# Gathers without an index bound: absent sources read some row of the table instead of being skipped

**Trace summary.** How to read it: one execution, slowest core, us unless ns; L and a number is a source line. 1 busy time by engine, 2 the same in 40 slices (tenths; PEclk the granted TensorE clock), 3 DMA queues, 4 the chain that set the end, 5 groups by cost and what they waited for, 6 DMA issues and landing times. The chain is left out here.

```text
span 9332.0 us, 77454 instructions
## 1 busy us (share of the span) xinstructions
PE 5706.7 (61%) x19953; PEld 3078.5 (33%) x19953; DVE 5329.1 (57%) x14589; ACT 3223.6 (35%) x5537; POOL 6368.2 (68%) x6274
## 2 busy tenths in 40 slices
PE   6656565665669956464646300498997986710397
PEld 5623232332335423232323100143333653400264
DVE  4235454544546566665656578644458975520596
ACT  0034343443423334342424201243444763300254
POOL 7777777777777577777777777775770007767477
PEclk7578787878879978787877655699998998855698
DMA  6764332332369823232323222222333542222353
GB/s 163 125 147 123 102 102 87 105 101 87 104 168 261 234 92 102 82 101 89 101 86 99 82 77 80 68 73 70 80 81 121 190 147 75 78 51 54 97 174 120
DMA packets 1086302, 1021.92 MB, mean 110 GB/s; under 512 B 653551, under 2 KB 709245, under 8 KB 1073313
## 3 DMA queue, kind: packets, MB, share of 16 engines
q1 hardware_dynamic: 847422, 884.62, 30.5%
q0 software_dynamic: 200480, 130.29, 7.4%
q10 hardware_dynamic: 37955, 2.05, 0.4%
HBM read 494.44 MB, written 599.31 MB: 117 GB/s over the span
## 5 line engine op out<-in xcount | busy, mean ns | idle before, releaser
L815 POOL DMA_INDIRECT gathered<-u,place_of_source x1564 | 1640.2, 1049 | 512.7 <-issue 475.3
L815 POOL DMA_INDIRECT gathered<-hop,place_of_source x1564 | 1606.6, 1027 | 506.9 <-issue 475.4
L848 DVE TENSOR_TENSOR weighted<-gathered,bank 128x512 f32<-128x512 f32 (+1 forms) x490 | 335.7, 685 | 1394.3 <-DMA gathered<-hop,place_of_source 681.4
L862 DVE SCALAR_TENSOR_TENSOR sums<-sums,same_as_before,weighted 128x64 f32<-128x64 f32 x3510 | 985.7, 281 | 96.2 <-DVE weighted L848 40.7
L814 POOL DMA_INDIRECT gathered<-x,row_of_source x782 | 765.2, 978 | 305.9 <-issue 232.3
L875 DVE SCALAR_TENSOR_TENSOR first_node_sum<-sums,ends_first,first_node_sum 128x64 f32<-128x64 f32 x2786 | 776.2, 279 | 7.0 <-DVE sums L862 5.9
L531 PE MATMUL bank<-dense_tmp,mean 128*128 128x512 f32 x980 | 530.3, 657 | 79.6 <-ACT dense_tmp L540 78.2
L2699 POOL DMA_INDIRECT out_dram<-lane_out,node_to_write x392 | 395.8, 1010 | 216.2 <-issue 116.4
L815 POOL DMA_INDIRECT gathered<-y,place_of_source x391 | 405.8, 1038 | 187.0 <-issue 118.8
L836 PE MATMUL bank<-sums,goes_on_into 128*128 128x64 f32 x22 | 7.3, 434 | 854.1 <-DVE sums L862 854.1
L531 PE MATMUL bank<-dense_a,center 128*128 128x512 f32 x588 | 419.6, 828 | 158.8 <-DVE dense_a L555 107.1
(11 more groups left out here) (533 smaller groups left out, 14366.4 us busy)
## 6 DMA issues: line engine op xcount, KB each, us to landing
head_sums<-head_sums SPq DMA_DIRECT2D x98, 1024.0 KB, 4.7
y<-conv_out SPq DMA_DIRECT2D x294, 256.0 KB
conv_out<-y SPq DMA_DIRECT2D x245, 256.0 KB, 3.2
hop<-sums SPq DMA_DIRECT2D x196, 256.0 KB, 2.1
turned<-rows_turned SPq DMA_DIRECT2D x196, 256.0 KB, 2.7
cat<-turned SPq DMA_DIRECT2D x196, 256.0 KB
u<-conv_out SPq DMA_DIRECT2D x196, 256.0 KB, 2.0
lane_raw<-x SPq DMA_DIRECT2D x196, 256.0 KB, 3.7
```

The source lines that it names most:

```text
L815: return e.indirect_dma_start(out=into, out_offset=None, in_=tab, in_offset=at, bounds_check=top, oob_is_err=False)
L848: e.tensor_tensor(weighted[g % 2][:, 0:n, :], st.rows_of(g), over(st.weight[:, cols], D), ALU.mult).then_inc(st.weighed.handle, 1)
L862: e.scalar_tensor_tensor(s[:, k, :], b, go[:, t:t + 1], m[:, k, :], ALU.mult, ALU.add).then_inc(st.summed.handle, 1)
```

**Timings so far.**

| | us |
|---|---|
| median of 3 runs (9333.66 to 9336.35) | 9334.75 |
| the profiled execution | 9333.71 |
| its span, first to last instruction | 9332.0 |
| POOL busy | 6368.2 (68%) |
| PE busy | 5706.7 (61%) |
| DVE busy | 5329.1 (57%) |
| ACT busy | 3223.6 (35%) |

**Computes.**

```python
def _tag_conv(x, row, col, norm, W, b):
    out = x @ W[0]
    h = x
    for k in range(1, K + 1):          # K = 5
        msg = h[row] * norm[:, None]
        h = jax.ops.segment_sum(msg, col, num_segments=N_NODES)
        out = out + h @ W[k]
    return out + b

h = jax.nn.leaky_relu(_tag_conv(x, row, col, norm, W0, b0), negative_slope=0.01)
h = jax.nn.leaky_relu(_tag_conv(h, row, col, norm, W1, b1), negative_slope=0.01)
```

**Change tried.** The bound is taken from the gather of `x` and from all stages that read at `found`. For that every index must be in range:

- SP loads the destinations a second time, into `found` (cleared first), before it loads them into `dsti`; the gather of `x` reads `found`. Edges that don't exist read row 0.
- In the table of places an absent node gets `ABSENT` plus a row number that depends on the node, 512 * block + partition, which takes three instructions on 128x784 elements where one stood.
- In hop 1 `found` receives the place with the bit of `ABSENT` masked off (a TENSOR_SCALAR in place of a COPY), and one more instruction, a CAST, puts the unmasked place in `d`, where a single copy after the hop stood before.

```diff
     def feed_vector(e, st, g, wd=None, numbered=None):
         if st.placed:
-            e.tensor_copy(found[:, cols], ring[g % RING][:, 0:n, 0].bitcast(I32))
+            e.tensor_scalar(found[:, cols], ring[g % RING][:, 0:n, 0].bitcast(I32), ABSENT - 1, None, ALU.bitwise_and)
+            e.tensor_copy(numbered[:, cols], ring[g % RING][:, 0:n, 0].bitcast(I32))
...
-                hops.append(Stage(hop[k - 1], RP - 1, found, norm, "hop", into=hop[k]))
-            top = Stage(hop[HOPS - 1], RP - 1, found, norm, "top")
+                hops.append(Stage(hop[k - 1], None, found, norm, "hop", into=hop[k]))
+            top = Stage(hop[HOPS - 1], None, found, norm, "top")
...
-            ups = [Stage(utab[k + 1], RP - 1, found, norm, "up", k) for k in range(HOPS - 1, -1, -1)]
+            ups = [Stage(utab[k + 1], None, found, norm, "up", k) for k in range(HOPS - 1, -1, -1)]
...
-                e.wait_ge(*dst_in(48))
-                last_row = e.to_reg(N - 1)
+                e.wait_ge(*taken(48))
...
-                        gather(e, x, dsti[:, t:t + 1], flat(ring[i])[:, k * D:(k + 1) * D], last_row).then_inc(xc_got[i].handle, 16)
+                        gather(e, x, found[:, t:t + 1], flat(ring[i])[:, k * D:(k + 1) * D], None).then_inc(xc_got[i].handle, 16)
...
-                e.tensor_scalar(absent, table[:, :, :, 0], 0.0, float(ABSENT + 1), ALU.is_equal, ALU.mult).then_inc(tv.handle, 1)
+                e.tensor_scalar(some_row, step_row[:, 0:DB].rearrange("p (j a) -> p j a", a=1).to_broadcast([P, DB, K8]),
+                                float(RP // DB // P * P), icol[:, 0:1], ALU.mult, ALU.add).then_inc(tv.handle, 1)
                 e.wait_ge(*tv(5))
+                e.tensor_scalar(some_row, some_row, float(ABSENT + 1), None, ALU.add).then_inc(tv.handle, 1)
+                e.wait_ge(*tv(6))
+                e.scalar_tensor_tensor(absent, table[:, :, :, 0], 0.0, some_row, ALU.is_equal, ALU.mult).then_inc(tv.handle, 1)
...
+                    e.dma_start(found[0:FULL, 0:T], whole(dst)).then_inc(taken.handle, 16)
+                    e.dma_start(found[FULL:P, 0:REST], rest(dst)).then_inc(taken.handle, 16)
+                    e.dma_start(found[0:P, T:C], col(dst[0:(P - 1) * T + 1:T])).then_inc(taken.handle, 16)
                     e.dma_start(dsti[0:FULL, 0:T], whole(dst)).then_inc(dst_in.handle, 16)
...
+                    e.memset(found[:], 0)
                     e.memset(dsti[:], NO_NODE)
...
-                            e.tensor_copy(d[:, 0:T], found[:, 0:T])
```

More of the change, by code:

```diff
@@ L836, in carry_tensor, with feed_vector @@
         e.matmul(carried_b, link[:], s[:, K8 - 2, :], start=True, stop=True).then_inc(st.carried.handle, 1)
-    def feed_vector(e, st, g, wd=None):
+    def feed_vector(e, st, g, wd=None, numbered=None):
         n, c0 = tiles(g), g * K8
@@ L1105, in main @@
             it, ia, counted_ = sem("index_tensor", 3), sem("index_scalar", 1), sem("index_counted", 4)
+            taken = sem("rows_to_take", 16 * 3)
             dst_in, rest_in, tile_in = sem("dst_loaded", 16 * 3), sem("edges_loaded", 16 * 5), sem("edges_loaded", 16 * 6)
             planes_out, planes_in = sem("rows_stored0", 16 * 4), sem("rows_stored1", 16 * 4)
-            sel_, tv = sem("index_vector", 2), sem("index_vector", 6)
+            sel_, tv = sem("index_vector", 2), sem("index_vector", 8)
             stepped, expanded = sem("index_tensor", 1), sem("index_tensor", 1)
@@ L1353, in table_vector @@
                 absent = one_hot[0].rearrange("p s q -> p (s q)")[:, 0:DB * K8].rearrange("p (j k) -> p j k", k=K8)
-                e.tensor_scalar(absent, table[:, :, :, 0], 0.0, float(ABSENT + 1), ALU.is_equal, ALU.mult).then_inc(tv.handle, 1)
+                some_row = one_hot[0].rearrange("p s q -> p (s q)")[:, DB * K8:2 * DB * K8].rearrange("p (j k) -> p j k", k=K8)
+                e.tensor_scalar(some_row, step_row[:, 0:DB].rearrange("p (j a) -> p j a", a=1).to_broadcast([P, DB, K8]),
+                                float(RP // DB // P * P), icol[:, 0:1], ALU.mult, ALU.add).then_inc(tv.handle, 1)
                 e.wait_ge(*tv(5))
+                e.tensor_scalar(some_row, some_row, float(ABSENT + 1), None, ALU.add).then_inc(tv.handle, 1)
+                e.wait_ge(*tv(6))
+                e.scalar_tensor_tensor(absent, table[:, :, :, 0], 0.0, some_row, ALU.is_equal, ALU.mult).then_inc(tv.handle, 1)
+                e.wait_ge(*tv(7))
                 e.scalar_tensor_tensor(table[:, :, :, 0].bitcast(I32), table[:, :, :, 0], -1.0, absent, ALU.add, ALU.add
@@ L1359, in table_store @@
             def table_store(e, blocks):
-                e.wait_ge(*tv(6))
+                e.wait_ge(*tv(8))
                 for b in blocks:
@@ L1913, in _ @@
                             slot = FREE + n * NG + g
-                            feed_vector(e, st, g, wd)
+                            feed_vector(e, st, g, wd, d)
                             e.wait_ge(*st.stored[g % 3](16 * (g // 3)))
```

**Effect.** Run time went down by 1.6%.

| | us |
|---|---|
| median after, 4 runs (9171.45 to 9194.61) | 9182.40 |
| median before, 4 runs (9323.56 to 9336.35) | 9334.20 |
| ratio, with its 95% interval | 0.984 (0.9823 to 0.9857) |
| the profiled execution after | 9190.57 |
| its span | 9188.8 |

The change is faster by 1.6%, and the forecast of 9185 is 3 us from the median. The two profiled executions differ by 9333.71 - 9190.57 = 143 us, 9 us less than the medians.

What follows compares the result with a forecast made beforehand. POOL's gathers were taken to bound eight of the nine stages reading at `found`. The profiled 9333.71 us less 160 plus 10.4 for the start gave 9184, and 9185 with the median 1.04 above that execution; range 9170 to 9222.

Steps and rivals of the forecast that it cites:

- What bounds the kernel: Of nine stages reading at `found`, POOL's gather issue bounds eight: hops 2 to 4 and the five `ups`, not `top`.
- 53 ns a gather: On POOL, a gather without a bound takes 944 ns instead of 997, whatever the table; bounds 45 and 53 ns.
- 160 us for the eight stages: Saving in hops 2 to 4 and the five `ups`: seven stages at 20.7 us and one at 15.
- Its own sign for a forecast that is too low: In the profile after: `top` above 600 us, or gather means above 1000 ns beside medians of 944.
- The last of the `ups`: Final `ups` stage: DVE's slack is tight, so 15 us saved instead of 20.7, bounds 9 and 20.7.
- `top`, 0: Stage `top`: PE is busy throughout at 11.44 us per group, so faster gathers gain 0; the stage stays 594 us.
- the ring: In `top`, six group buffers that a faster POOL fills by running ahead, after which it waits.
- the 20 to 25 us: In `top`, the worst-case part of 49 us added DMA engine time that doesn't fit; a rival priced 24 us, chance 0.22.
- Hop 1, 0: Hop 1: gathers had no bound; DVE's 9 us of added work is hidden under its waits, so 0.
- The start, 10.4: Before hop 1: added SP loads 8.2 us, memset 0.4 and DVE's table 1.8 delay hop 1; bounds 5 and 12.
- Delays of single gathers: Rival: delays in hops 2 to 4 and the `u` stages grow with rows fetched, 226 us more, 9411 us; chance 0.04.
- The whole, 9185: Whole kernel: forecast median of 9185 us, chance 0.62; chance of being faster 0.92.

Runs made afterwards that it cites:

- the kernel with more traffic: Changed kernel plus one load of 256 KB per group in `top`, in rows of 256 B, into a buffer nobody reads there: 9217.23 us, ratio 0.986.
- The run with one input: Changed kernel whose DVE add in the first four `ups` takes a PSUM bank instead of `y` from SBUF: 9154.73 us, ratio 0.9806.

**Why the prediction was right.**

**What bounds the kernel.** Right. Where POOL issues back to back the stages shrank, and `top` didn't.

**53 ns a gather.** Right in each part. The medians fell from 997 to 944, and putting the bound back with all rows fetched brought the 997 back. That the price doesn't depend on the rows was argued from two tables and is now shown.

**160 us for the eight stages.** Too much by 15: 57.5 + 72.5 + 15.0 = 145.0. The median stands for 8 x 391 x 0.053 = 166 us on POOL, but the means fell by only 47 ns a gather, so that the time above the medians grew from 127 to 147 us over the eight stages. The forecast's lower bound was 45 ns for that reason, and the eight stages lie inside it. Its own sign for a forecast that is too low, a mean above 1000 ns beside a median of 944, came in `u` with 1002.

The last of the `ups` gave 15.0 of the forecast 15. DVE's waits for gathers in the whole stage, from its first gather to the next stage's, before and after:

```profile
DVE weighted L848 <- DMA gathered<-u,place_of_source: 43.3, 46, 14.3
```

```profile
DVE weighted L849 <- DMA gathered<-u,place_of_source: 29.4, 22, 13.4
```

The longest one is that for the first group; without it 29.0 became some 16 us. So DVE's slack shrank by 14 us, and for 27 of the 49 groups it didn't wait, where before it was 3. But POOL still issued without waiting for anyone. From its first gather to its last it took 17.1 us less, which is 3.6 short of the 20.7 since more time went into late gathers, and what lies behind the last gather grew by 2.0 us. Of the 5.7 us that the forecast took off for DVE, at most 2.0 are thus DVE's; that the two parts add up to it is luck.

**`top`, 0.** Right, with -0.5 us; PE covers the stage. POOL hardly waited inside it (2.4 us for DVE), though, where the forecast had it stand once the ring is full: it was done earlier and stood behind the stage, 94.23 us instead of 68.24. Whether the DMA engines were near their end is open, as the kernel with more traffic ran into SP's queue too. GpSimd's queue took 12.5% of the engines in hop 2 and 12.0% in `top` (2611 to 3100), where I had 15 from the earlier trace rows, and the shares go past 1, to 1.05, before PE waits for anything. Those two are what the 20 to 25 us overlooked.

The forecast set the Trainium skill's "DMA: Bandwidth & Descriptors", section Specifications, a limit of about 358 GB/s per core, against the busy shares. The changed kernel agrees with that limit: it moved 278 GB/s at no cost, where by the shares it should have been late by 20 to 25 us. The kernel with more traffic was late at 284 GB/s, below the limit, but with SP issuing all the time, so it doesn't speak against it.

**Hop 1, 0.** Right: 507.9 instead of 508.7.

**The start, 10.4.** Right in its chain, and in its size as far as can be told. DVE's first work moved by 9.4 us to 47.63, and the blocks that wait for the table by 10.2. Hop 1 followed by 9.1 in the two traces; but five other traces with this start, that with the bound among them, had it 15 to 20 us later than the one trace before, beyond the forecast's bound of 12. The medians of 10 and 13 runs give 9.0, with an interval of 1 to 19.

**Delays of single gathers.** The rival is refuted, since the rows have no part in the delays. But delays are where the missing 15 us went: the time above the medians grew by 20 us, and for one instruction it is shown that DVE causes part of them. The Trainium skill's "SBUF — State Buffer", section "Who interferes with whom", says that DVE instructions with two SBUF inputs contend with GpSimd's reads, and infers that they leave descriptor writing alone. The run with one input agrees with the first half: with the second SBUF input gone, gathers beside the add came late 24 times instead of 85. What in an indirect DMA is held up isn't shown; it may be the reading of its indices. It doesn't fit a reading by which `tensor_tensor` never delays a gather. The CAST and the TENSOR_SCALAR that hop 1 got left the mean of its gathers where it was, 973 ns after 974.

**Not foreseen.** 5.8 us behind the convolution, mostly in the pair stage, whose code didn't change. The nine kernels that share this code took 3372.6 to 3382.3 us from there to the end in their traces, the one before 3388.1, so it may be no more than the spread of single traces.

**The whole, 9185.** That it came within 3 us is in part luck. The forecast was 149.6 us less than before; the two traces gave 143.0, with 15 us less from the eight stages than forecast and 5.8 from where nothing was expected, and the medians gave 151.8, 9 us more than the traces, for which no cause is known.

**What to carry over.**

If a gather's table can have a harmless row for every index, make the indices valid and drop the bound: 53 ns a gather of 128 rows here, wherever the issuing engine sets the length, and nothing where another engine does. Spread the filler indices over at least 128 rows; with one row for all the same change is slower by 2.2% instead of faster by 1.6%. And look at the time between DMAs on a queue at the program's start: three of four loads of 127 partitions held it for 7 to 8 us each, and all four split into 112 and 15 gave 26 us, more than the change's own start cost. A load added to a stage costs the queue that issues it too, and must be counted there before the DMA engines are blamed.

**What the hardware did that I had not expected.**

- Reads of one same 256 B row are slow: some 0.14 us more of DMA engine time each, by an estimate from the shares, 65.5% of the engines where spread rows take 12.5%. With 128 neighbouring rows it was 12.8%.
- A bound costs POOL 53 ns per indirect DMA of 128 rows, whether or not it skips any.
- The DMA engines' busy share goes past 1 and doesn't tell when transfers come late: 1.05 with PE busy for all of the 115 us (277 GB/s, SP's queue held for 65.1 us), 1.06 with PE at 108.67 us (284 GB/s, SP's queue held for 109.5 us).
- A load of 127x391 elements behind another such load holds SP's queue for 7.1 to 8.2 us, and the first one for 2.25 us; as 112x391 and 15x391 each part takes 0.4 us.
- A DVE add of 128x512 with both inputs in SBUF delays gathers beside it; with one input in PSUM the gathers' mean fell by 12 to 17 ns in the four stages that have it, while the add took 676 ns after 681.
